# Engine program order changed in both loop phases of a three-stage attention and feed-forward kernel

## The diff under test

No instruction is added or dropped; the stages stand in another order in the lists of TensorE, ScalarE, VectorE and GpSimd. In phase 1 the halves `numer(1, .)` and `numer(2, .)` become neighbours, `turn_numer` comes ahead of them and `turn_y` after. In phase 2 `numer(4)`, `numer(5)` and `numer(6)`, `numer(7)` become neighbours; the three `turn_qk(0, .)` stand together behind `down(5)`; ScalarE takes `evacuate(0, 0)` ahead of `relu(6)` and `own_norm` ahead of `stack_hi(1)`. On VectorE `own_apply` goes ahead of the second root chain. On GpSimd `own_rstd` goes ahead of `sines(1)`. Shown are TensorE's two phases and the first parts of phase 2 of ScalarE and VectorE (indentation cut).

```diff
@@ -645,58 +645,58 @@
             for t in range(NT):
                 qkv(s.b, t, NSEQ)
         return
-    qk(a, 2)
     up(5)
     down(4)
-    values(0)
+    qk(a, 2)
     up(6)
     qk(a, 3)
+    values(0)
+    up(7)
+    down(5)
     turn_keys(0)
-    down(5)
-    up(7)
     values(1)
     own_norm()
+    down(6)
     turn_keys(1)
-    down(6)
+    down(7)
     state(0)
-    down(7)
-    state(1)
     scores(0)
     up(0)
     numer(0, 0)
+    state(1)
+    up(1)
+    numer(0, 1)
     state(2)
-    numer(0, 1)
-    up(1)
     scores(1)
+    down(0)
     turn_numer(0)
-    down(0)
     numer(1, 0)
+    numer(1, 1)
     turn_y(0)
-    numer(1, 1)
+    scores(2)
     project(0)
-    scores(2)
+    up(2)
     turn_numer(1)
-    up(2)
     numer(2, 0)
+    numer(2, 1)
+    next_norm(0)
     turn_y(1)
-    next_norm(0)
-    numer(2, 1)
+    scores(3)
     project(1)
-    scores(3)
+    down(1)
     turn_numer(2)
     next_norm(1)
-    down(1)
-    turn_y(2)
     numer(3, 0)
     numer(3, 1)
+    turn_y(2)
+    up(3)
     project(2)
-    up(3)
+    qkv(s.b, 0, a + 1)
     turn_numer(3)
+    up(4)
+    turn_y(3)
     down(2)
-    turn_y(3)
-    up(4)
     project(3)
-    qkv(s.b, 0, a + 1)
     qkv(s.b, 1, a + 1)
     qkv(s.b, 2, a + 1)
     qkv(s.b, 3, a + 1)
@@ -879,59 +879,59 @@
     down(4)
     up(6)
     up(7)
+    down(5)
     turn_qk(0, 0)
     turn_qk(0, 1)
-    down(5)
     turn_qk(0, 2)
     scores(0)
+    own_norm()
+    scores(1)
     down(6)
-    scores(1)
-    own_norm()
+    up(0)
     turn_qk(1, 0)
     turn_qk(1, 1)
+    up(1)
+    turn_qk(1, 2)
     down(7)
-    turn_qk(1, 2)
     numer(0)
     numer(1)
-    up(0)
     scores(2)
+    turn_qk(2, 0)
+    turn_qk(2, 1)
     turn_numer(0)
-    up(1)
-    turn_qk(2, 0)
+    down(0)
     turn_y(0)
+    turn_qk(2, 2)
     scores(3)
-    down(0)
-    turn_qk(2, 1)
-    turn_qk(2, 2)
     project(0)
     numer(2)
     numer(3)
+    scores(4)
+    turn_numer(1)
     up(2)
     turn_qk(3, 0)
-    scores(4)
-    turn_numer(1)
+    turn_y(1)
     down(1)
     turn_qk(3, 1)
-    turn_y(1)
     scores(5)
+    turn_qk(3, 2)
+    project(1)
+    next_norm(0)
     numer(4)
-    project(1)
-    turn_qk(3, 2)
     numer(5)
     scores(6)
-    next_norm(0)
     turn_numer(2)
     up(3)
-    numer(6)
+    next_norm(1)
     turn_y(2)
     scores(7)
     down(2)
     project(2)
-    next_norm(1)
+    down(3)
+    numer(6)
     numer(7)
-    down(3)
+    up(4)
     turn_numer(3)
-    up(4)
     qk(s.next_a, 0, b)
     turn_y(3)
     qk(s.next_a, 1, b)
@@ -1184,42 +1184,42 @@
         raw(b, 3)
     relu(5)
     stack_hi(0)
+    evacuate(0, 0)
     relu(6)
-    evacuate(0, 0)
     evacuate(0, 1)
     evacuate(0, 2)
     relu(7)
     exps(0)
+    own_norm()
     stack_hi(1)
     exps(1)
-    own_norm()
     evacuate(1, 0)
     evacuate(1, 1)
     stack_hi(2)
     evacuate(1, 2)
+    relu(0)
+    relu(1)
     evacuate_numer(0)
-    relu(0)
     exps(2)
-    relu(1)
+    stack_hi(3)
...
@@ -1666,73 +1666,73 @@
               lambda: norm_lo(at, turn_a, Q), False)
         return
     sums(0)
+    sums(1)
     cosines(0)
-    sums(1)
     roots(0)
     rotate(0)
     sums(2)
     norm_qk(0)
+    low(5)
     cosines(1)
-    sums(3)
-    low(5)
     stack_lo(0)
     rotate(1)
-    low(6)
-    roots(1)
-    cosines(2)
-    norm_qk(1)
+    sums(3)
     own_apply()
     if guarded:
         maxima(0)
+    roots(1)
+    if guarded:
+        maxima(1)
+    low(6)
+    norm_qk(1)
+    own_norm_lo()
     stack_lo(1)
-    low(7)
+    cosines(2)
     rotate(2)
     norm_qk(2)
-    if guarded:
-        maxima(1)
-    own_norm_lo()
-    finish_second(s)
+    low(7)
+    cosines(3)
     stack_lo(2)
-    cosines(3)
...
```

More of the change, by code:

```diff
@@ L1089, in phase1 @@
                     qk_exp(1)
-                    values(0)
                     relu(6)
                     qk_exp(2)
-                    keys(0)
                     qk_exp(3)
+                    values(0)
                     relu(7)
                     values(1)
+                    keys(0)
                     own_norm()
@@ L1100, in phase1 @@
                     evacuate_numer(0)
+                    evacuate_numer(1)
                     y_hi(0)
-                    evacuate_numer(1)
                     relu(1)
                     relu(2)
+                    evacuate_numer(2)
                     y_hi(1)
                     next_norm(0)
-                    evacuate_numer(2)
                     next_norm(1)
                     y_hi(2)
+                    relu(3)
                     evacuate_numer(3)
-                    relu(3)
+                    raw(s.b, 0)
                     y_hi(3)
                     relu(4)
-                    raw(s.b, 0)
                     raw(s.b, 1)
@@ L1199, in phase2 @@
                     evacuate(1, 2)
+                    relu(0)
+                    relu(1)
                     evacuate_numer(0)
-                    relu(0)
                     exps(2)
-                    relu(1)
+                    stack_hi(3)
+                    evacuate(2, 0)
+                    evacuate(2, 1)
                     y_hi(0)
-                    evacuate(2, 0)
-                    stack_hi(3)
                     exps(3)
-                    evacuate(2, 1)
                     evacuate(2, 2)
                     evacuate_numer(1)
+                    exps(4)
                     relu(2)
                     evacuate(3, 0)
-                    exps(4)
                     y_hi(1)
@@ L1483, in phase1 @@
                     phi(0)
+                    low(6)
+                    phi(1)
+                    phi(2)
+                    phi(3)
                     own_apply()
-                    phi(1)
-                    low(6)
-                    phi(2)
+                    low(7)
                     by_parity(0)
-                    phi(3)
                     by_parity(1)
-                    low(7)
                     own_norm_lo()
+                    finish_first(s)
                     state(0)
-                    finish_first(s)
-                    state(1)
                     mask(0)
                     low(0)
+                    state(1)
                     next_stats()
@@ L1500, in phase1 @@
                     mask(1, (0, 1))
+                    mask(1, (2, 3))
                     normalise(0)
-                    mask(1, (2, 3))
+                    next_apply()
                     y_lo(0)
-                    next_apply()
+                    mask(2, (0, 1))
                     residual(0)
-                    mask(2, (0, 1))
+                    mask(2, (2, 3))
                     normalise(1)
-                    mask(2, (2, 3))
+                    f1_stats(0)
+                    low(1)
                     y_lo(1)
+                    mask(3, (0, 1))
+                    residual(1)
                     next_norm_lo(0)
-                    low(1)
-                    residual(1)
-                    mask(3, (0, 1))
+                    mask(3, (2, 3))
                     normalise(2)
-                    mask(3, (2, 3))
+                    next_norm_lo(1)
                     y_lo(2)
+                    f1_stats(1)
                     low(2)
-                    next_norm_lo(1)
-                    f1_stats(0)
                     residual(2)
-                    f1_stats(1)
                     normalise(3)
@@ L1526, in phase1 @@
                     residual(3)
+                    low(4)
                     f1_stats(3)
-                    low(4)
                 def phase2(s):
@@ L1686, in phase2 @@
                         maxima(0)
+                    roots(1)
+                    if guarded:
+                        maxima(1)
+                    low(6)
+                    norm_qk(1)
+                    own_norm_lo()
                     stack_lo(1)
-                    low(7)
+                    cosines(2)
                     rotate(2)
                     norm_qk(2)
-                    if guarded:
-                        maxima(1)
-                    own_norm_lo()
-                    finish_second(s)
+                    low(7)
+                    cosines(3)
                     stack_lo(2)
-                    cosines(3)
                     if guarded:
                         maxima(2)
-                    normalise(0)
+                    finish_second(s)
                     rotate(3)
@@ L1702, in phase2 @@
                     norm_qk(3)
+                    low(1)
+                    normalise(0)
                     y_lo(0)
-                    stack_lo(3)
-                    low(1)
                     if guarded:
                         maxima(3)
+                    stack_lo(3)
                     residual(0)
-                    next_stats()
                     if guarded:
                         maxima(4)
+                    next_stats()
                     normalise(1)
@@ L1715, in phase2 @@
                         maxima(5)
```

(13 more changed lines are left out.)

## The program it belongs to

```python
x = x + attn_a(layernorm(x))      # linear attention: elu+1 features, causal cumulative sums, 16 heads of 16
x = x + ffn(layernorm(x))         # ternary weights, 256 -> 1024 -> 256, relu
x = x + attn_b(layernorm(x))      # window of 64, rms norm, rotary, q gain, 16 heads on 4 key heads, pair mix
x = x + ffn(layernorm(x))         # same weights
# x: (32, 512, 256) float32; all of the 32 sequences are independent
```

## Baseline

| | value |
|---|---|
| time, median of 3 | 3087.94 us |
| the profiled execution's own time, and its span | 3091.3 us, 3089.5 us |
| TensorE matmul busy | 2913.1 us (94%) |
| TensorE weight load busy (overlaps) | 2292.2 us (74%) |
| VectorE busy | 2358.1 us (76%) |
| ScalarE busy | 1844.8 us (60%) |
| GpSimd busy | 461.3 us (15%) |
| mean granted TensorE clock | 0.986 of full |
| HBM traffic | 12 GB/s over the span |

### Its profile

How to read it: one execution, slowest core, us unless ns; L and a number is a source line. 1 busy time by engine, 2 the same in 40 slices (tenths; PEclk the granted TensorE clock), 3 DMA queues, 4 the chain that set the end, 5 groups by cost and what they waited for, 6 DMA issues and landing times. The chain is left out here.

```text
span 3089.5 us, 73872 instructions
## 1 busy us (share of the span) xinstructions
PE 2913.1 (94%) x24644; PEld 2292.2 (74%) x24644; DVE 2358.1 (76%) x5980; ACT 1844.8 (60%) x3717; POOL 461.3 (15%) x1047
## 2 busy tenths in 40 slices
PE   5799999999999999999999999999999999999987
PEld 4677777777777777777777777777777777777765
DVE  5577788777788777788777788777788777788754
ACT  2366665566665566665566665566665566665555
POOL 4111111111111111111111111111111011111010
PEclk8899999999999999999999999999999999999998
DMA  2000000000000000000000000000000000000000
GB/s 65 8 11 17 16 16 3 14 16 16 16 16 3 14 16 16 16 16 3 14 16 16 16 16 3 14 16 16 16 16 3 14 16 16 16 16 3 15 10 17
DMA packets 42114, 44.83 MB, mean 15 GB/s; under 512 B 2640, under 2 KB 41424, under 8 KB 42064
## 3 DMA queue, kind: packets, MB, share of 16 engines
q1 hardware_dynamic: 42064, 44.20, 4.7%
HBM read 21.12 MB, written 16.78 MB: 12 GB/s over the span
## 5 line engine op out<-in xcount | busy, mean ns | idle before, releaser
L983 ACT ACTIVATE f_r<-HID,b1c 128x512 f32<-128x512 f32 x512 | 352.6, 689 | 525.0 <-PE HID L430 523.0
L450 PE MATMUL Y<-w2t,f_hh 128*128 128x256 f32 x2048 | 550.5, 301 | 5.3 <-DVE f_hl L1324 5.3
L450 PE MATMUL Y<-w2t,f_hl 128*128 128x256 f32 x2048 | 513.0, 283 | 0.0
L1324 DVE TENSOR_TENSOR f_hl<-f_r,f_hh 128x512 fp32r<-128x512 f32 x512 | 351.9, 687 | 130.3 <-ACT f_hh L984 122.2
L430 PE MATMUL HID<-ff_xh,w1t 128*128 128x512 f32 x1024 | 435.5, 425 | 4.6 <-DVE ff_xl L1316 4.6
L450 PEld LDWEIGHTS Y<-w2t,f_hh 128*128 128x128 f32 x2048 | 389.8, 190 | 49.1 <-issue 28.9
L430 PE MATMUL HID<-ff_xl,w1t 128*128 128x512 f32 x1024 | 407.0, 397 | 0.0
L450 PEld LDWEIGHTS Y<-w2t,f_hl 128*128 128x128 f32 x2048 | 391.7, 191 | 3.2
L984 ACT ACTIVATE f_hh<-HID,b1c 128x512 fp32r<-128x512 f32 x512 | 350.9, 685 | 0.0
L1161 ACT ACTIVATE a_qz<-Q 128x512 f32<-128x512 f32 x512 | 280.1, 610 | 2.8 <-PE Q L782 2.7
L1430 DVE TENSOR_TENSOR a_s<-Q,cst 128x512 f32<-128x512 f32 x384 | 248.8, 682 | 42.1 <-PE Q L576 42.1
(11 more groups left out here) (192 smaller groups left out, 7248.4 us busy)
## 6 DMA issues: line engine op xcount, KB each, us to landing
x<-in_x SPq DMA_DIRECT2D x32, 512.0 KB, 4.2
out<-x SPq DMA_DIRECT2D x32, 512.0 KB, 3.1
b_vm<-b_v SPq DMA_DIRECT2D x64, 96.0 KB, 2.1
x<-in_w SPq DMA_DIRECT2D x2, 512.0 KB, 4.5
a_s<-in_w_qkv SPq DMA_DIRECT2D x1, 768.0 KB, 5.1
ff_xn<-in_w SPq DMA_DIRECT2D x1, 512.0 KB, 6.6
f_r<-in_w SPq DMA_DIRECT2D x1, 512.0 KB, 7.0
cst<-in_const SPq DMA_DIRECT2D x1, 389.0 KB, 5.6
```

Source lines behind the costliest of these rows:

```text
L450: mm = pe.matmul(Y[t // 2][:, (t % 2) * D:(t % 2 + 1) * D], h[:, fb % 2, t * P:(t + 1) * P], w2t[:, fb, :], start=False, stop=(fb == FB - ...
L983: act.activation(f_r[:, fb % 2, :], banks[fb % 2][:], ACT.Relu, bias=b1c[:, fb:fb + 1]).then_inc(f_rr, 1)
L1324: dve.tensor_tensor(f_hl[:, fb % 2, :], f_r[:, fb % 2, :], f_hh[:, fb % 2, :], ALU.subtract).then_inc(f_lo, 1)
```

## A guess before measuring

TensorE, 94% busy, was taken to bound the kernel; 1.7 us of added waits less 0.6 for fewer matmul-kind changes, some absorbed, made about 0.9 us a turn, 28 us over 31 turns: 3115 us, range 3068 to 3142 us.

## Timing with the edit

The edit cost 1.3% of the run time.

The changed kernel takes 3128.26 us (median of 4 runs, 3126.16 to 3133.39) against 3089.26 us: a ratio of 1.0127, 95% interval 1.011 to 1.0145. It is slower by 39 us. The profiled execution took 3133.39 us, its span is 3131.6 us.

What follows compares the result with a forecast made beforehand.

Steps and rivals of the forecast that it cites:

- The late evacuations: Start of phase 2: evacuate(0, 0) ahead of relu(6) makes the scores start 1.0 us later than before, with no filler.
- Further waits of 0.6 to 1.0 us behind it: Phase 2, behind the late scores: waits for relu(7), turn_qk(2, 1), which needs relu(1), and the first numerator's evacuation.
- some was absorbed: Whole turn: part of 1.7 us of waits less 0.6 is absorbed, leaving about 0.9 us a turn.
- what phase 1 gives: Phase 1: waits come out even, moving from numerators to turn_y and scores; about three fewer matmul-kind changes, about 0.1 us each.
- The sum: Whole kernel: 1.7 less 0.6, some absorbed, about 0.9 us a turn slower, 28 us over 31 turns, 3115 us.

## Review

### Why the prediction came out as it did

A turn is one pass of the pipeline's loop, 92.76 us in the kernel before and 94.33 us in the changed one. The main cause of the outcome is the new order at the head of phase 2, from the last feed-forward blocks of the old sequence to the first projection. With this part alone put back in the changed kernel a turn takes 91.86 us and the kernel 3057.31 us; with it, 94.33 and 3128.26 us. Of these 2.47 us a turn, 1.08 are TensorE's clock falling to half at the stalls: filling one stall with matmuls that produce nothing, at unchanged start times, kept the clock at 1.00 and took the turn to 93.25 us.

The other 1.39 us are there at full clock, and the trace shows them as waiting. The waits that the new head brings are 0.34, 1.56, 0.61, 0.26 and 0.24 us, 3.0 together; with the old head they are 0.95 and 0.48 us, 1.4 together. Of the 1.6 us more, 0.2 come back between the waits; fewer changes between kinds of matmul are the likely reason, which was not tested.

Against them stands phase 1, whose new order alone gives 1.00 us a turn (3052.42 us, 1.1% faster than before). The sum per turn is 92.76 less 1.00 plus 0.10 (second part of phase 2) plus 1.39 plus 1.08: 94.33 us. The terms hold in this order only: the same phase 1 is worth 1.24 us when it is added to the new phase 2 (95.57 to 94.33 us), where it also changes how long the clock is low (88.7 and 81.4 us in 26 turns).

- **The late evacuations.** The prediction put the scores of phase 2 about 1.0 us later, because ScalarE now runs relu(6) between the first two evacuations and down(5) no longer fills the time. That held: from the first transpose to the scores it took 3.13 us in place of 2.50, and the two idle waits 1.90 in place of 0.93. As an account of the longer turn it was only half of it. With ScalarE's relu(6) put ahead of the evacuations again in the changed kernel (3098.73 us) the wait fell from 1.56 to 0.48 us, and waits of 0.42 and 0.39 us for VectorE took its place: there the second root chain stands ahead of low(6) now, and low(6) began only when the chain was done. The turn became 1.10 us shorter all the same, mostly through the clock: the time at half clock in 26 turns fell from 81.4 to 27.3 us, and turns that keep the full clock differ by 0.2 us only (93.3 and 93.1).
- **Further waits of 0.6 to 1.0 us behind it.** The prediction expected them for relu(7), for the query transpose that needs relu(1), and for the first numerator's evacuation. Found: 0.61 us at full clock for relu(7), and 0.26 and 0.24 us for two others, the low half of the first projection and the second numerator's evacuation. The wait for relu(1) was not there. The sum, 1.1 us, is near what was expected, by other waits than those named. At full clock the part from the first scores to the third numerator is 0.54 us longer than with the head of phase 2 in the old order (14.69 against 14.15), so some was absorbed, as was said.
- **The step that failed: what phase 1 gives.** The prediction had its waits come out even and 0.3 us a turn gained, for three fewer changes between kinds of matmul at 0.1 us each. With phase 1 alone changed a turn is 1.00 us shorter. The waits did come out about even (2.45 us a turn shown before, 2.57 with phase 1 alone changed), but as a balance of two changes: within phase 1 they fell by 0.4 us, and the wait ahead of phase 2's first transposes grew by 0.5. The gain is in the time from start to start between the waits: 0.82 us of it in the blocks of projections and attention inputs, more of which now stand next to each other. That fewer changes of kind are the reason fits this, but was not tested; waits too short to be shown as such could be part of it. Counting changes in the lists and taking 0.1 us for each was too coarse; what each edge gave was not measured by itself.
- **The term that was missing: the clock.** The prediction costed the stall by its length only. The change added 0.97 us of idle time to a stretch, and the prediction did not ask whether TensorE, at a granted clock of 1.00 all through the steady part before, would keep it. It did not in 22 of 26 turns, and that term, 1.08 us a turn, is larger than the whole 0.9 us that the sum came to.
- **The sum.** Forecast 0.9 us a turn and 3115 us, measured 1.57 us a turn and 3128.26 us. By terms: phase 2 at full clock 1.2 us forecast (1.7 of waits, 0.3 back for fewer changes, 0.2 absorbed) and 1.49 measured; phase 1 -0.3 and -1.00; the clock 0 and 1.08. That the time came as near to 3115 us as it did is luck in part: the clock left out (1.08) and phase 1 underrated (0.70) cancel.

The Trainium skill, "TensorE: Matmul & The Clock Gate", section "What's actually happening", says that the throttled state is the default and that recent activity releases it; the trace agrees, with the clock at 1.00 through every steady turn of the kernel before, and in the changed kernel, in the turn that was read closely, at 0.50 behind 4 us of which TensorE worked for 1.50. The Trainium skill, "TensorE: Matmul & The Clock Gate", section "HAM oscillation — how this bites in real kernels", reckons the extra time as half of the throttled time. By that, 81.4 us would cost 41 us over the 26 turns; measured are 28 us (1.08 us times 26), about a third of the time at half clock. The same length of low clock costs differently by where it falls: 0.4 us a turn with relu(6) ahead of the evacuations in the changed kernel, 0.7 or 1.3 us in the changed kernel, and 1.4 us with one evacuation ahead of relu(6) in the kernel before. That TensorE waits for other engines in a part of such a stretch is the likely reason, not a tested one. The measurement decides.

Left open: which single edit of the head of phase 2 makes its remaining 1.39 us. The first evacuation ahead of relu(6) costs 1.55 us a turn at full clock in the kernel before (3142.02 us), and 0.2 us in the changed one, so something in the new order hides it. The waits point to VectorE's root chain ahead of low(6); a version with both undone and TensorE's order kept was not tried. How the 1.00 us of phase 1 divides among its moved stages is open too.

### What to carry to other kernels

Cost a stall on TensorE twice where several fall close together: by its length, and by the clock that may fall behind it; six useless matmuls in one stall made this kernel 0.7% faster. In a program of fixed lists, removing one wait shows only what the next engine allows, so read the list of every engine that feeds the same stretch before an order is judged by one wait. And time the halves of a large reordering apart: here one half was 1.1% faster, the other 3.1% slower, and both together looked like a small loss.

### What the runs showed of the hardware that was not expected

- Short waits, none above 1.56 us, cost the clock when they stand close together. In the changed kernel, waits of 0.34, 1.56 and 0.61 us with little work between them go with a clock of 0.50 in 22 of 26 turns, and in 8 of these the clock fell before the wait of 1.56 us was over. With the first evacuation moved ahead of relu(6) in the kernel before, waits of 0.45, 1.12 and 1.05 us with feed-forward blocks between them brought it in 4 of 26, and the changed kernel with relu(6) ahead of the evacuations again, whose waits behind the transposes are 0.35, 0.48, 0.61, 0.42 and 0.39 us, in 8 of 26.
- Turns repeat to within 0.3 us where the clock stays (92.7 to 92.8 us before, 91.7 to 92.0 us with the old head of phase 2 in the changed kernel), and differ by up to 2.2 us in the changed kernel, where some turns escape the low clock.
- An edge between kinds of matmul costs even without a wait: behind a numerator (32-column tiles) the first projection matmul lasts 0.39 us and the next 0.28, and 0.22 us pass from start to start against 0.12. The Trainium skill, "TensorEngine Tiling (Array Packing)", section "Key Properties", says that a change of tiling mode drains the engine; the trace agrees with about 0.1 us. It is not the change of tile alone, though: behind transposes on the same 128x128 tile the first matmul of `down` lasts 0.35 us and 0.19 us pass to the next (kernel before, no wait shown):

```profile
1550.73 0.35 PE L450 MATMUL Y<-w2t,f_hh 128*128 128x256 f32 x1
1550.92 0.28 PE L450 MATMUL Y<-w2t,f_hl 128*128 128x256 f32 x1
```
